# State-space chunk loop: the next chunk's preparation moved four to five steps forward in the turn

## What was changed

Only the places of work in the turn are changed. The steps of PREPARE from the transpose of x (part 4.5 before, 0.5 now) to the half-0 softplus and products lie earlier; dt of the second half is made at 10.5 (14 before); only the transposes of du0 stay at 15. The layer-norm scaling of x is done in part 14 of the turn before (`early_part`), no longer in part 2.5 of its own turn. The eight silus of ScalarE, one block at part 8 before, are now four after the convolution at 4.5 and four after z at 5.5. The stores of the block diagonals are issued ahead of the store of the residual rows. A few steps beside them (du1, xb, moments, the scatters) move by half a part or a step.

```diff
@@ -47,17 +47,17 @@
 RING = 4
 
 RANK_PART = 4.75
-PREPARE = ([(4.5, f"xT{b}") for b in range(CH_B)]
-           + [(5.5 + h / 2, f"in{h}{b}") for h in range(HALVES) for b in range(CH_B)]
-           + [(7.5 + h / 2, f"conv{h}{b}") for h in range(HALVES) for b in range(CH_B)]
-           + [(8.5 + h / 2, f"z{h}{b}") for h in range(HALVES) for b in range(CH_B)]
-           + [(9.5, f"proj{b}") for b in range(CH_B)]
-           + [(10.5, f"bT{b}") for b in range(CH_B)]
-           + [(11 + 3 * h, f"dt{h}{b}") for h in range(HALVES) for b in range(CH_B)]
+PREPARE = ([(0.5, f"xT{b}") for b in range(CH_B)]
+           + [(1.5 + h / 2, f"in{h}{b}") for h in range(HALVES) for b in range(CH_B)]
+           + [(4 + h / 2, f"conv{h}{b}") for h in range(HALVES) for b in range(CH_B)]
+           + [(5.5 + h / 2, f"z{h}{b}") for h in range(HALVES) for b in range(CH_B)]
+           + [(7, f"proj{b}") for b in range(CH_B)]
+           + [(8.5 + 2 * h, f"dt{h}{b}") for h in range(HALVES) for b in range(CH_B)]
+           + [(9.5, f"bT{b}") for b in range(CH_B)]
            + [(15, f"du0{b}") for b in range(CH_B)])
-SCAN = [(6, f"du1{b}") for b in range(CH_B)] + [(12.5, f"yT0{b}") for b in range(CH_B)]
+SCAN = [(6.5, f"du1{b}") for b in range(CH_B)] + [(12.5, f"yT0{b}") for b in range(CH_B)]
 FINISH = ([(3.5, f"yT1{b}") for b in range(CH_B)] + [(5, f"out{b}") for b in range(CH_B)]
-          + [(6.5 + b / 2, f"xb{b}") for b in range(CH_B)]
+          + [(7.5 + b / 2, f"xb{b}") for b in range(CH_B)]
           + [(12, f"hT{b}") for b in range(CH_B)]
           + [(13.5, f"hR{b}") for b in range(CH_B)] + [(14.5, f"logit{b}") for b in range(CH_B)])
 ROUTE = [(RANK_PART, "rank0"), (RANK_PART, "rank1")]
@@ -70,7 +70,7 @@
 ROW_OF_T = BLK * RUN_OF_T
 SKEW = BLK // NEAR * (NEAR * ROW_OF_T + NEAR * RUN_OF_T)
 
-SCATTER_STEP = (5, 6, 6, 7, 7, 8, 8, 8)
+SCATTER_STEP = (5, 6, 7, 7, 8, 8, 9, 9)
 
 LAST_HC = (11, 13, 15)
 PARTS = [n / 2 for n in range(2 * STEPS)]
@@ -450,6 +450,7 @@
                     sp.dma_start(x_sb[:, :, :], x_v[(i + 2) % CHUNKS]).then_inc(s_x, 16)
                 if prepare:
                     store_c_rows(i + 1)
+                    store_diagonals(i + 1)
                 if finish:
                     rows = rows_of_chunk(f)
 
@@ -466,7 +467,6 @@
                     if not is_last(f):
                         gate_rows()
                 if prepare:
-                    store_diagonals(i + 1)
                     sp.wait_ge(s_crows, 16 * (i + 2))
                 for pair in range(PAIRS):
                     if prepare:
@@ -691,25 +691,25 @@
                     act.copy(duT[:, half, b * BLK_B:(b + 1) * BLK_B, :].rearrange("p k c -> p (k c)"), src).then_inc(s_duT, 1)
 
             def early_part(j, k):
-                if k == 9.5:
+                if k == 8:
                     inverse_std(j, mv, s_mv, s_lnv, s_rstd)
+                if k == 14:
+                    normalise(j, x_sb, x_sb, mv, shift, s_shift, s_xn)
 
             def prepare_part(j, k, banks):
-                if k == 2.5:
-                    normalise(j, x_sb, x_sb, mv, shift, s_shift, s_xn)
-                if k == 4.5:
+                if k == 0.5:
                     if not known(j, 3):
                         act.wait_ge(s_logit, 2 * (j - 2))
                     for b in range(CH_B):
                         src, at = take(banks, f"xT{b}"), bass.ds(j * CH_B + b, 1)
                         act.activation(hT[:, b * SEQ:(b + 1) * SEQ], src, ACT.Identity, scale=mod_cols[:, 1, at],
                                        bias=mod_cols[:, 0, at]).then_inc(s_hT, 1)
-                if k in (5.5, 6):
-                    half = int(2 * (k - 5.5))
+                if k in (1.5, 2):
+                    half = int(2 * (k - 1.5))
                     for b in range(CH_B):
                         src = take(banks, f"in{half}{b}")
                         act.copy(xin[:, half, b, PAD:], src).then_inc(s_xin, 1)
-                if k == 8:
+                if k == 4.5:
                     if not known(j, 2):
                         act.wait_ge(s_yg, 4 * (j - 1))
                     for half in range(HALVES):
@@ -717,19 +717,20 @@
                             src = take(banks, f"conv{half}{b}")
                             act.activation(u[:, parity(j), half, b * SEQ:(b + 1) * SEQ], src, ACT.Silu,
                                            bias=vec[:, half, TAPS:TAPS + 1]).then_inc(s_u, 1)
+                if k == 5.5:
                     for half in range(HALVES):
                         for b in range(CH_B):
                             src = take(banks, f"z{half}{b}")
                             act.activation(zs[:, parity(j), half, b * SEQ:(b + 1) * SEQ], src, ACT.Silu
                                            ).then_inc(s_zs, 1)
                     act.preload_act_table_set("natural_log_exp_and_others")
-                if k == 9.5:
+                if k == 7:
                     if not known(j, 1):
                         act.wait_ge(s_crows, 16 * j)
                     for b in range(CH_B):
                         src = take(banks, f"proj{b}")
                         act.copy(proj[:, b * SEQ:(b + 1) * SEQ], src).then_inc(s_proj, 1)
-                if k == 10.5:
+                if k == 9.5:
                     if known(j, 1):
                         act.wait_ge(s_mask, 1)
                     elif known(j, 2):
@@ -743,17 +744,17 @@
                                                   src[:, 0:BLK_B * STATES].rearrange("p (k q s) -> p q k s", q=PAIRS, s=2),
                                                   ACT.Copy, scale=near_mask[:, m:m + 1])
                         last.then_inc(s_bT, 1)
-                if k in (11, 14):
-                    half = int(k == 14)
+                if k in (8.5, 10.5):
+                    half = int(k == 10.5)
                     if not known(j, 1):
                         act.wait_ge(s_dt, 2 * j)
                     for b in range(CH_B):
                         src = take(banks, f"dt{half}{b}")
                         act.activation(v_dt[:, half, b * SEQ:(b + 1) * SEQ], src, ACT.Identity,
                                        bias=vec[:, half, TAPS + 1:TAPS + 2]).then_inc(s_v, 1)
-                if k == 11.5:
+                if k == 9:
                     log1p_exp(j, 0)
-                if k == 13.5:
+                if k == 12:
                     high_part(j, 0)
                 if k == 15:
                     copy_duT(j, 0, banks)
@@ -763,7 +764,7 @@
                     log1p_exp(j, 1)
                 if k == 3.5:
                     high_part(j, 1)
-                if k == 6:
+                if k == 6.5:
                     copy_duT(j, 1, banks)
 
             def copy_y(i, half, b):
@@ -781,8 +782,8 @@
                     for b in range(CH_B):
                         src, at = take(banks, f"out{b}"), bass.ds(f * CH_B + b, 1)
                         act.activation(gated_out[:, b, :], src, ACT.Identity, scale=mod_cols[:, 4, at]).then_inc(s_ga, 1)
-                if k in (6.5, 7):
-                    b = int(k == 7)
+                if k in (7.5, 8):
+                    b = int(k == 8)
                     src = take(banks, f"xb{b}").rearrange("p (q d) -> p q d", d=D)
                     act.copy(x1[:, b * (SEQ // P):(b + 1) * (SEQ // P), :], src).then_inc(s_x1, 1)
                 if k == 9.5:
@@ -805,12 +806,15 @@
                 act.wait_ge(s_logit, 2 * (f + 1))
                 act.activation(probs[:, :, :], probs[:, :, :], ACT.Exp).then_inc(s_exp, 1)
 
-            early_part(0, 9.5)
+            early_part(0, 8)
+            early_part(0, 14)
             for part in PARTS:
                 prepare_part(0, part, Banks(0, 0, 0, 0, [PREPARE]))
                 if part == 8:
-                    early_part(1, 9.5)
-                if part == 13.5:
+                    early_part(1, 8)
+                if part == 11:
+                    early_part(1, 14)
+                if part == 12:
                     exps(0, 0)
             for k in range(1, AHEAD):
                 exps(0, k)
@@ -830,11 +834,14 @@
                         finish_part(i - 1, part, banks)
                     if part == 15 and finish:
                         soften(i - 1)
+                    if prepare and part == 0.5:
+                        prepare_part(i + 1, part, banks)
                     if scan:
                         half1_part(i, part, banks)
                     if prepare:
                         early_part(i + 2, part)
-                        prepare_part(i + 1, part, banks)
+                        if part != 0.5:
+                            prepare_part(i + 1, part, banks)
                     if part in (9.5, 10) and scan:
                         copy_y(i, 0, int(part == 10))
 
@@ -952,20 +959,20 @@
                                   du_parts[:, :, 0, :], ALU.subtract).then_inc(s_low, 1)
 
             def early_part(j, k):
-                if k == 8.5:
```

(27 more changed lines are left out.)

## The computation

```python
h = layernorm(x) * (1 + ca) + sa
xz = bf16(h) @ in_proj_w.T;  x_in, z = split(xz)
u = silu(causal_depthwise_conv(x_in, conv_w, 4 taps) + conv_b)
proj = u @ x_proj_w.T                  # dt_raw (64), B (16), C (16)
delta = softplus(dt_raw @ dt_proj_w.T + dt_proj_b)
for t in range(512):                   # state: 256 channels x 16
    s = exp(delta_t * A) * s + (delta_t * u_t) * B_t
    y_t = sum(s * C_t, states)
out = ((y + u * D_skip) * silu(z)) @ out_proj_w.T
x = x + ga * out
h2 = layernorm(x) * (1 + cb) + sb
e = argmax(h2 @ router_w.T)            # one expert of 8 for each token
x = x + gb * (relu(h2 @ expert_fc[e]) ** 2 @ expert_proj[e])
```

## Baseline

| | before |
|---|---|
| median of 3 runs | 1079.9 us (1075.67 to 1083.47) |
| profiled execution, its own time | 1079.97 us |
| its span | 1078.2 us |
| VectorE busy | 895.0 us (83%) |
| TensorE busy | 748.8 us (69%) |
| GpSimd busy | 741.6 us (69%) |
| ScalarE busy | 668.2 us (62%) |
| 512 scans of 128x512 on VectorE, from 59.7 to 872.1 us | 587.6 us, 1201 ns each |

### Its profile

One profiled execution on the slowest core, in us unless ns is written; L12 is line 12 of the kernel. 1 busy time (PEld: TensorE's weight loads), 2 busy tenths in 40 slices (PEclk: granted clock), 3 DMA queues, 4 the chain that ended last, 5 costly groups with the idle time before them and its releaser, 6 DMA issues.

```text
span 1078.2 us, 21344 instructions
## 1 busy us (share of the span) xinstructions
PE 748.8 (69%) x6936; PEld 644.5 (60%) x6966; DVE 895.0 (83%) x1317; ACT 668.2 (62%) x958; POOL 741.6 (69%) x410
## 2 busy tenths in 40 slices
PE   3356767777677667767776877586767653799995
PEld 1145656566556555556665666465656542799995
DVE  2689899977987898899879888988899964588885
ACT  4575868876686767776867686779656331243431
POOL 2056799766896788778867886888689443166665
PEclk9758899988998998899879988998899895799998
DMA  2540086039414931591178117912871528454542
GB/s 65 204 110 21 4 205 156 3 66 233 104 60 71 248 90 52 128 252 34 45 171 208 41 49 163 205 57 53 183 168 52 164 81 251 106 140 128 136 132 64
DMA packets 95694, 126.73 MB, mean 118 GB/s; under 512 B 18128, under 2 KB 72736, under 8 KB 95648
## 3 DMA queue, kind: packets, MB, share of 16 engines
q1 hardware_dynamic: 88672, 108.00, 41.7%
q0 software_dynamic: 6400, 17.34, 4.6%
q10 hardware_dynamic: 576, 0.79, 0.3%
HBM read 95.10 MB, written 26.80 MB: 113 GB/s over the span
## 4 chain that ended last, share of the span: by engine, by line
PE 21%; DVE 19%; issue 14%; ACT 13%; POOL 3%; SPq 2%; DMA 2%; DVEq 1%; ACTq 1%; POOLq 0%
DVE h L1072 14%; PE y L1367 5%; ACT decay L640 5%; PE y L1454 3%; PE drive L1347 3%; PE drive L1441 3%; DMA decay<-sorted_d 1%; POOL sorted_d L557 1%; ACT h L661 1%; POOL h L585 1%; PE side L1298 1%; SPq L493 1%; PE side L1326 1%; PE side L1232 1%; ACT bT L742 1%
## 5 line engine op out<-in xcount | busy, mean ns | idle before, releaser
L585 POOL TENSOR_TENSOR h<-h,c_rep 128x1024 f32<-128x1024 f32 x250 | 581.8, 2333 | 222.4 <-DVE h L1072 218.0
L1072 DVE TENSOR_TENSOR_SCAN h<-decay,drive 128x512 f32<-128x512 f32 x512 | 587.6, 1201 | 70.7 <-PE drive L1347 64.6
L640 ACT ACTIVATE decay<-dt,a_neg 128x1024 f32<-128x1024 bf16 x256 | 278.6, 1145 | 119.9 <-DVE h L1072 119.8
L1367 PE MATMUL y<-ident_f,h 128*128 128x128 f32 x2048 | 301.0, 296 | 35.8 <-ACT y_sb L774 32.1
L1367 PEld LDWEIGHTS y<-ident_f,h 128*128 128x128 f32 x2048 | 249.2, 155 | 39.2 <-ACT y_sb L774 22.2
L1347 PE MATMUL drive<-diag,duT 128*128 128x128 bf16 x2048 | 173.9, 234 | 121.8 <-DVE h L1072 121.1
L1347 PEld LDWEIGHTS drive<-diag,duT 128*128 128x128 bf16 x2048 | 140.0, 106 | 164.1 <-DVE h L1072 119.8
L601 POOL DMA_INDIRECT out<-h2T,ids x72 | 90.1, 1251 | 67.8 <-DVE h2T L1173 51.0
L858 ACT ACTIVATE uz<-drive 128x512 f32<-128x512 f32 x72 | 43.0, 598 | 85.7 <-PE drive L1441 84.5
L1441 PE MATMUL drive<-decay,c_rep 128*128 128x128 f32 x576 | 70.0, 282 | 0.7 <-ACT decay L849 0.7
L1441 PEld LDWEIGHTS drive<-decay,c_rep 128*128 128x128 f32 x576 | 68.4, 198 | 1.1 <-ACT decay L849 1.1
(11 more groups left out here) (161 smaller groups left out, 867.9 us busy)
## 6 DMA issues: line engine op xcount, KB each, us to landing
c_rep<-c_rows_d SPq DMA_DIRECT2D x64, 512.0 KB, 12.2
diag<-diag_d SPq DMA_DIRECT2D x112, 256.0 KB, 13.1
decay<-sorted_d SPq DMA_DIRECT2D x72, 128.0 KB
decay<-sorted_d SPq DMA_DIRECT2D x72, 64.5 KB
x_sb<-x_in SPq DMA_DIRECT2D x9, 512.0 KB, 3.5
diag_d<-h SPq DMA_DIRECT2D x16, 256.0 KB, 12.0
x<-x_in SPq DMA_DIRECT2D x8, 512.0 KB, 15.9
h<-x SPq DMA_DIRECT2D x7, 512.0 KB, 4.0
```

The lines of the kernel that those rows point to most:

```text
L585: pool.tensor_tensor(hk, hk, c_rep[:, pair, :, b * SEQ:(b + 1) * SEQ], ALU.mult).then_inc(s_hc, 1)
L640: last = act.activation(decay[:, DECAY_SLOT[k], s, :], dt[:, half, :], ACT.Exp, scale=a_neg[:, half, 2 * pair + s:2 * pair + s + 1])
L1072: last = dve.tensor_tensor_scan(h[:, k % H_RING, s, t0], decay[:, DECAY_SLOT[k], s, t0], pairs[:, :, s], 0.0, ALU.mult, ALU.add)
L1367: last = pe.matmul(y[:, b, q * P:(q + 1) * P], h[:, k % H_RING, s, t0:t0 + P], ident_f[:, :], start=first and q == 0, stop=final and q == ...
```

## On the chip

The kernel now needs 1.2% more time.

The kernel after takes 1092.84 us (median of 4 runs, 1090.77 to 1094.18) against 1078.9 us before (now the median of 4 runs as well): a ratio of 1.0125, 95% interval 1.0105 to 1.0144. It is slower, and outside the range that was given.

The account below looks back on a forecast made before the run. VectorE was taken to bound the loop; 4.3 us of waits won less 1.5 us back gives about 2.8 us a turn, over seven turns about 20 us off 1079.9, so 1060 us, range 1034 to 1088 us.

Parts of the forecast that it names:

- VectorE bounds the loop and only its waiting changes: Whole turn: VectorE busy 90.19 of 102.70 us, its work unchanged, so only some 12.5 us of idle time and gaps winnable.
- 4.3 us a turn would be won in the later half: Later half of the turn: two VectorE waits, 4.3 us together, were expected to go for the most part.
- the two waits that were named: Later half: VectorE waits 2.79 us for the drive and 1.49 us at the end of the half-0 preparation.
- the 1.49 us at the end of the half-0 preparation: Later half: VectorE's second wait, 1.49 us, expected to go for the most part.
- The 2.79 us: Later half: VectorE's wait for the drive after ScalarE's late decay factors, expected to go for the most part.
- 1.5 us would come back near step 5: Near step 5: about 1.5 us a turn lost again through two more table loads and rank products queueing in the side banks.
- The two table loads: Part 5.5: decay factors between the two silu groups should cost two more loads, 2 x 1.28 = 2.6 us of ScalarE.
- the rank products queue behind the convolution's silus: Near step 5, in the two side banks: queueing given as part of the 1.5 us coming back.
- The way to the other side: Steps 4.5 to 7: ScalarE overfull, TensorE blocked on a side bank, VectorE loses 2 us a turn, 1094 us; slower chance 0.20.

## Looking back

### Why the prediction was wrong

The forecast was that 4.3 us of waiting would go in each turn and 1.5 us come back. The measured loss of 1.25% comes from two new costs that the earlier preparation brought, in step 4 and in step 10 of a turn, and they are worth more together than all it won. First, the convolution now claims the two side banks (the PSUM banks that all side products pass through) right behind the returned y, whose reader is VectorE's gate. TensorE stood 3.62 us there in a turn, and VectorE then waited 3.79 us for the next drive. With the return of y and the gate half a step earlier, and nothing else changed, the kernel took 1076.6 us instead of 1092.8. Second, the decay factors between the two silu groups bring two more table loads on ScalarE. With the silus of z ahead of those decay factors, and so two loads fewer, it took 1074.0 us. That this is a cost is shown; where it falls is another matter than was thought, for the gain came in step 10, where VectorE's small operations no longer waited out GpSimd's multiplies, and how the one brings about the other stays open. With both it took 1053.6 us, 2.0% less than the kernel before. So the idea of the change was worth its while, and its new meeting points undid it.

- **That VectorE bounds the loop and only its waiting changes** left out a term. The forecast put the change of VectorE's busy time at nothing, since no work was added; in a turn it rose from 90.19 to 93.38 us, 3.2 us, where the turn lost 3.8 us. Two instructions were held under GpSimd's multiplies: softplus' operation 3.31 us instead of 1.65 (1.20 where it is free), a copy of 128x8 numbers 2.11 us instead of 0.17. The first hold mostly covers a wait that would have been there, the second adds to the turn. The Trainium skill (SBUF — State Buffer, Who interferes with whom) says that a VectorE instruction with two SBUF inputs and a GpSimd instruction that reads SBUF contend, and that a VectorE instruction in a two-port mode and GpSimd shut each other out for a whole instruction; the trace agrees with such a lock: both end at or 1.1 us after the end of the multiplies, and the scans, whose drive is read from PSUM, keep their 1.2 us.
- **That 4.3 us a turn would be won in the later half** had about the right size, for another reason than was given. VectorE's waiting in steps 10 to 15 fell from 8.9 to 3.4 us a turn (turns 2 to 6). Of the two waits that were named, the 1.49 us at the end of the half-0 preparation went. The 2.79 us did not go: TensorE waited 3.70 us before and 3.85 us after for ScalarE's copy of y, and VectorE now merely does softplus' operation meanwhile. The largest wait that went, 2.7 us in step 12, had not been named. So this number is partly luck.
- **That 1.5 us would come back near step 5** is the step that failed. In turns 2 to 6 VectorE's waiting grew by 4.6 us a turn in steps 3 and 4 and by 1.1 us in steps 6 to 8, 5.7 us in all, and the 3.7 us a turn of longer instructions, all but a little in step 10, come on top. The two table loads were foreseen at 2.6 us of ScalarE; with the better order kept and only the two loads put back in, the time rose from 1074.0 to 1085.7 us, and in the traces almost all of it falls in turns 4 to 6. The order by itself has no cost clear of the noise (3.7 us by the ratios). The Trainium skill (ScalarE: Activation LUTs, What ACT_TABLE_LOAD costs) gives about 1283 ns for a load, and the trace agrees at 1.28 us; of a further drain of about 1380 ns, which it states, the trace shows nothing: the decay factors end by 406.44 us, the load runs from 406.46 to 407.74 and the silus begin at 407.75.
- **That the rank products queue behind the convolution's silus** was a small item (VectorE waited 0.69 us for them in the turn that was read). The claim one place ahead of it, of the convolution behind the gate, was not looked at, and is five times that. About 1.4 us of its 3.79 us is TensorE's clock, which was granted at 0.55 behind the 3.62 us of standstill; behind a standstill of 1.17 us it stayed at 1.00, and the same products took 2.35 us.
- **The way to the other side** that was named, a ScalarE overfull in steps 4.5 to 7 with TensorE blocked on a side bank, at 1094 us, came near the measured time only in part by its mechanism. It had 2 us lost in each of seven turns; lost were 3.4 us in five, and one turn was shorter. The bank at fault in step 4 is freed by VectorE, not by ScalarE. TensorE was indeed blocked on a silu in step 6, 3.35 us, but taking that block away moved the wait to step 7 and won 0.2 us a turn there.
- **The later scatters**, which the sum left out, are not a cause by themselves: put into the kernel before they left it at 1076.9 us, and taken out of the kernel after they left it at 1092.0 us. Without them the wait for the last scatter went, but GpSimd ran three multiplies back to back and held softplus' operation 6.63 us. With that operation half a step earlier as well the time fell to 1083.5 us. So of the 5.1 us that step 10 grew by, 1.2 us is an operation moved there, 4 us are the wait for the scatter and the held copy, and a hold takes their place when the scatters go. A copy of y made earlier on ScalarE was not tried.

### What to carry to other kernels

When work is moved between fixed places in a software pipeline, walk the ring of shared banks from each new claim to the reader of the bank's last content, and ask on which engine and in which place that reader stands: a producer that reaches its claim a place before the reader blocks everything behind it, the critical feed too. When a stall is taken away, look whether the next step has grown by as much, since the gain can lie elsewhere or nowhere. When a step gets shorter, split its length into waiting and work: work that went to another step is no gain. A net result near zero may hide two large opposite sums, so compare the length of each step of a turn before a change is kept or thrown away.

### What the runs showed of the hardware

A VectorE instruction as small as 128x8 int32 (0.17 us alone) took 2.11 to 2.43 us where it fell under a multiply of GpSimd, and one of 1.20 us took up to 6.63 us under three of them. GpSimd did not slow down for these: its three multiplies took 6.30 us, 2.1 us each. It goes the other way round as well. In turn 3 of the kernel after every multiply that started 0.15 to 0.17 us behind an operation of 1.20 us on VectorE with two SBUF inputs took 3.02 to 3.04 us. So the one that came second waited.

TensorE's granted clock fell from 1.00 to 0.55 in the 3.8 us behind a standstill of 3.62 us, and stayed at 1.00 behind one of 1.17 us. The drive's eight products took 1.02 us instead of 0.61 there.
